# First pass of an attention kernel: the make-up difference issued as two single matmuls behind two sums

**Trace summary.** One profiled execution on the slowest core, in us unless ns is written; L12 is line 12 of the kernel. 1 busy time (PEld: TensorE's weight loads), 2 busy tenths in 40 slices (PEclk: granted clock), 3 DMA queues, 4 the chain that ended last, 5 costly groups with the idle time before them and its releaser, 6 DMA issues.

```text
span 1876.5 us, 26020 instructions; the slowest of 8 cores (1872.4 to 1876.5 us)
## 1 busy us (share of the span) xinstructions
PE 1742.3 (93%) x9314; PEld 874.4 (47%) x9314; DVE 1815.5 (97%) x1946; ACT 1730.5 (92%) x2410; POOL 377.0 (20%) x485
## 2 busy tenths in 40 slices
PE   9999999999999999999999988788888888888888
PEld 6666666654444444444444443333333333333333
DVE  7999999999999999999999989999999999999998
ACT  7888888889999999999999879999999999999997
POOL 3472220012222122222222220000010000000010
PEclk9999999999999999999999989999999999999999
DMA  5000000004444244442444420000000000000000
GB/s 113 1 1 2 1 1 1 1 9 67 68 71 71 50 70 68 67 74 50 72 70 68 77 57 1 1 1 1 1 1 1 1 0 1 1 0 1 1 0 14
DMA packets 43930, 54.20 MB, mean 29 GB/s; under 512 B 4040, under 2 KB 41688, under 8 KB 43736
## 3 DMA queue, kind: packets, MB, share of 16 engines
q0 software_dynamic: 29328, 40.71, 13.2%
q1 hardware_dynamic: 14472, 11.83, 2.9%
HBM read 2.90 MB, written 0.59 MB: 2 GB/s over the span
## 4 chain that ended last, share of the span: by engine, by line
PE 60%; ACT 26%; DVE 7%; issue 7%; POOL 0%; ACTq 0%; DVEq 0%; POOLq 0%
PE ps L496 18%; ACT ps L788 18%; PE ps L433 17%; PE ps L505 16%; DVE negm L879 5%; ACT p_third L788 4%; PE ps L589 2%; ACT p_late L788 2%; PE ps L478 2%; ACT p_early L788 1%; PE ps L611 1%; DVE absd L835 1%; PE ps L633 1%; PE ps L469 0%; PE ps L517 0%
## 5 line engine op out<-in xcount | busy, mean ns | idle before, releaser
L879 DVE TENSOR_REDUCE negm<-ps 128x1 f32<-128x1024 f32 x648 | 740.0, 1215 | 15.1 <-PE ps L589 14.5
L589 PE MATMUL ps<-qs,th 128*128 128x512 f32 x1296 | 480.2, 453 | 117.3 <-ACT ps L788 65.9
L788 ACT ACTIVATE ps<-ps,negm 128x1024 f32<-128x1024 f32 x432 | 470.2, 1088 | 4.6 <-DVE negm L879 4.0
L866 DVE TENSOR_TENSOR psum_p<-p,psum_p 128x1536 f32<-128x1536 f32 (+1 forms) x288 | 434.5, 1557 | 5.5 <-ACT p L729 5.5
L729 ACT ACTIVATE p<-ps 128x1024 f32<-128x1024 f32 x432 | 411.4, 1025 | 25.3 <-PE ps L496 25.3
L835 DVE CUSTOM_DVE_ANT_1 absd<-ps,absd 128x920 f32<-128x920 f32 (+1 forms) x360 | 380.2, 1114 | 16.0 <-PE ps L433 13.8
L433 PE MATMUL ps<-psd,th 128*128 128x460 f32 (+3 forms) x1440 | 375.0, 399 | 2.9 <-DVE part L835 1.8
L589 PEld LDWEIGHTS ps<-qs,th 128*128 128x128 f32 x1296 | 196.7, 191 | 382.6 <-ACT ps L788 228.4
L496 PE MATMUL ps<-th,ph 98*128 98x512 f32 x1296 | 359.6, 412 | 1.7 <-DVE part L835 1.4
L676 ACT ACTIVATE absd<-ps 128x920 f32<-128x920 f32 (+1 forms) x360 | 323.9, 940 | 26.8 <-PE ps L433 12.0
L496 PEld LDWEIGHTS ps<-th,ph 98*128 98x128 f32 x1296 | 226.3, 188 | 177.0 <-ACT p L729 89.4
(11 more groups left out here) (103 smaller groups left out, 917.2 us busy)
## 6 DMA issues: line engine op xcount, KB each, us to landing
q<-p POOLq DMA_DIRECT2D x138, 192.0 KB, 3.0
q<-p_more POOLq DMA_DIRECT2D x69, 192.0 KB, 3.0
x_sb<-x SPq DMA_DIRECT2D x9, 256.0 KB, 6.5
qs<-warm SPq DMA_DIRECT2D x14, 144.0 KB, 2.5
th<-warm SPq DMA_DIRECT2D x1, 1152.0 KB, 14.8
psd<-warm SPq DMA_DIRECT2D x1, 1152.0 KB, 19.9
qs<-warm SPq DMA_DIRECT2D x1, 1152.0 KB, 8.0
qs<-qk SPq DMA_DIRECT2D x6, 192.0 KB, 3.0
```

Of the source, the lines that this page charges most:

```text
L589: mm = nc.tensor.matmul(buffer(r)[:, c, :], th[:, t * 128:(t + 1) * 128], qs[:, at:at + BANK], start=True, stop=True)
L788: nc.scalar.activation(to, scores, ACT.Exp, bias=negm[:, s, n, j:j + 1], accum_out=ssum[:, s, n, j:j + 1]).then_inc(t_exp, 1)
L866: nc.vector.tensor_tensor(total, mine, total, ALU.add).then_inc(p_summed, 1)
L879: nc.vector.tensor_reduce(negm[:, s, n, j:j + 1], buffer(r).rearrange("p a n -> p (a n)"), AX.X, ALU.max, negate=True).then_inc(t_max, 1)
```

**Starting point.**

- measured, median of 3: 1888.6 us (1888.57 to 1889.56)
- profiled execution: 1878.28 us, its span 1876.5 us
- busy over the span: PE 93%, DVE 97%, ACT 92%, POOL 20%
- busy in 200 to 400 us: PE 199.13, DVE 196.03, ACT 177.46 us
- busy in 100 to 200 us: PE 99.16, DVE 97.37, ACT 88.59 us
- L835 (DVE, sum + absolute value, maximum): 360 times, 1114 ns each
- L676 (ACT, absolute value): 360 times, 940 ns each
- L433 (PE, sums and differences): 1440 matmuls, 399 ns each

**Task.**

```python
g, theta, phi = proj(Wg, bg), proj(Wt, bt), proj(Wp, bp)      # 32 channels
scores = jnp.einsum('bcn,bcm->bnm', theta, phi)               # N x N
att = jax.nn.softmax(scores, axis=-1)
y = jnp.einsum('bnm,bcm->bcn', att, g)
x = jnp.einsum('bcn,oc->bon', y, Wo) + bo[None, :, None] + x  # layer 0
...
attn = jax.nn.softmax(jnp.einsum('bnd,bdm->bnm', q, k), axis=-2)
out = jnp.einsum('bcm,bnm->bcn', v, attn) + x                 # layer 1
```

**Modification.** At the third unit after an item (from unit 9 on) no whole second difference is issued any more, only its first matmul ("half"). Its second matmul follows behind the next sum; at that unit, the fourth after the item, a whole further difference follows too, unless an item stands there. The place of each difference in the ring is that of its second part. The semaphore that tells ScalarE of the difference is raised by the second part.

```diff
         for g in range(A_UNITS):
             since = 0 if g in AT_UNIT else since + 1
-            lead = min(A_LEAD - 1 if since < 3 else A_LEAD, 1 + g // 2)
+            lead = min(A_LEAD - 1 if since < 4 else A_LEAD, 1 + g // 2)
             ahead = range(issued, min(g + lead + 1, A_UNITS))
             issued += len(ahead)
             A_ORDER += [("sum", g)] + ([AT_UNIT[g]] if since == 0 else []) + [("diff", k) for k in ahead]
-        RING = [item for item in A_ORDER if item[0] != "sum"]
+            if since == 3 and g >= 3 * A_LEAD and issued < A_UNITS:
+                A_ORDER.append(("half", issued))
+        HALVED = [k for name, k in A_ORDER if name == "half"]
+        RING = [item for item in A_ORDER if item[0] not in ("sum", "half")]
...
-            def half_unit(k, g, banks):
+            def half_unit(k, g, banks, parts=(0, 1)):
                 t, u = a_unit(g)
                 rows = P3 if g < FIRST_TILES * AU else K
-                for c in range(2):
+                for c in parts:
...
-                d = RING.index((name, k))
+                d = RING.index(("diff" if name == "half" else name, k))
                 if d >= 2:
                     pe.wait_ge(d_read, d - 1)
                 banks = ring_banks(d)
-                if name == "diff":
+                if name in ("diff", "half"):
...
-                    mm = half_unit(1, k, banks)
+                    if name == "half":
+                        half_unit(1, k, banks, (0,))
+                        continue
+                    mm = half_unit(1, k, banks, (1,) if k in HALVED else (0, 1))
```

**After the run.** New time over old: 1.009, so slower.

The changed kernel took 1903.8 us (median of 18 runs) against 1889.3 us for the kernel before, measured beside it: ratio 1.009, 95% interval 1.0068 to 1.0111, where 1884.0 us and a gain were forecast. Runs in which a die ran long at a lower granted clock are left out of the ratio. The lowest times are 1888.45 and 1878.18 us, 10.3 us apart.

A forecast was written before the change was run, and what follows sets the result against it. The prediction took VectorE to bound the first pass and summed 5.4 + 1.4 us saved after items, less 2.0 us lost at seven places, to 4.8 us off: 1884.0 us, range 1881.5 to 1887.8.

The forecast's parts named there:

- where the pass is bound: First pass: VectorE sets the time, busy 196 of 200 us from 200 to 400; TensorE matters only when sums come late.
- the seven places: Units 17 to 57 with the next item four units after: shared banks delay the half, 0.3 us lost each, 2 us.
- the strongest way to a loss: Halves hold sums behind ScalarE, 0.7 us uncompensated at seven places, a new 0.2 us wait at others: 1893 us.
- any slowdown: Whole kernel: chance of slower 0.05, against 0.60 for faster by over 0.2% and 0.35 for within 0.2%.
- the size of that loss: At the seven places: sum about 0.7 us later, less waits that fall away; about 0.3 us each, 2 us in all.
- the waits of 0.20 and 0.33 us: Waits around the late sum at the seven places, claimed to fall away with the balance of later work.
- the gain at all other places: After items, sum one matmul earlier, about 0.2 us: 27 items from 110 us save 5.4 us, about seven earlier 1.4.
- waits anyway: At the catching up after an item: the next difference waits 0.30 us for ScalarE anyway.
- What the sum left out: The sum, over the first pass: 5.4 + 1.4 - 2.0 = 4.8 us off; later passes only start earlier.

The follow-up runs named there:

- the second: The unaltered changed kernel measured again beside the kernel before: ratio 1.012 (1.0067 to 1.0172), all four kept runs between 1903.4 and 1904.1 us.
- the third: The unaltered changed kernel measured once more against the kernel before, in one call with two other orders: ratio 1.0033 (1.0002 to 1.0063).

**Why the prediction was wrong.**

A half is the first matmul of a difference that was split in two; a unit is one sum and one maximum; an item is one of the other small products that use the same two-place ring of banks as the differences.

**The main cause.** The first pass became 10.2 us longer (395.6 to 405.8 us), where it was forecast to become 4.8 us shorter. Seven halves make 7.7 us of that. They stand one unit ahead of an item (the items at units 17, 21, 25, 34, 38, 42, 57). The item takes the ring place between the two differences, so the half goes into the banks of the difference issued just ahead of it and waits until ScalarE has read that one. At unit 21 TensorE stood 1.42 us, the sum behind the half came late, and VectorE waited 1.06 us for it. With halves at those seven places alone the pass took 403.3 us and the kernel was 1.0036 times the time of before. With halves everywhere else it took 397.9 us (ratio 1.0012). With all halves at their units, but the second part ahead of the item, so that the half has other banks, it took 397.9 us as well (ratio 1.0006, not told from 1). It is the shared banks, then, and not the later catching up.

**Right: where the pass is bound, and that the seven places lose.** VectorE sets the pass; a late sum costs its full delay. The seven places and their reason, the banks shared with the difference just ahead, were named. As the strongest way to a loss the forecast gave 0.7 us uncompensated at each of them and a new wait of 0.2 us elsewhere, 1893 us in all, and held any slowdown for unlikely (0.05). That is what came in kind; its price for the seven was still too low.

**Wrong: the size of that loss.** The forecast had each sum 0.7 us late and took 0.4 us back, since the waits of 0.20 and 0.33 us around it were to fall away: 0.3 us each, 2 us in all. Measured were 7.7 / 7 = 1.1 us each. The first interval went from about 1.3 to 2.17 us. The profile of before has that delay:

```profile
45.07 0.72 PEld L433 LDWEIGHTS ps<-psd,th 96*128 96x128 f32 x4 [0.38 <-ACT absd L676]
```

These four loads are a difference and the sum behind it. A half that has to wait like the item behind them is let go at 46.11 instead of 45.07 us, and the sum comes behind one load instead of two (0.18 us each): 1.04 - 0.18 = 0.86 us late and not 0.7. The second interval stayed at 1.48 us, so nothing was given back, and 0.12 to 0.23 us came on top two units later. ScalarE idled 1.86 us while TensorE stood and then still had the item and the next differences to read. That this idle time kept the second interval long was not tested. The Trainium skill (PSUM — Partial Sum Buffer, section Engine vs sequencer instructions) says that matmuls start and complete in program order; by that rule a waiting half must hold back the sum behind it, and the trace agrees with its 1.06 us.

**Wrong: the gain at all other places.** The forecast took 0.2 us off each of about 34 items, 6.8 us, for a sum that comes one matmul earlier. The sum did come earlier: the interval of 1.36 us became 1.13. But the next one went from 1.05 to 1.25 and the one after from 1.04 to 1.09. The forecast had seen that the next difference waits 0.30 us for ScalarE, and read it as harmless ("waits anyway"). It was the binding wait: it ended 2.13 us after the same release by VectorE in both kernels, so the sum behind that difference came no earlier. In the kernel before, it was hidden, since VectorE had already lost 0.24 us one unit ahead. Cutting ScalarE's reads behind the items to half their columns, with the matmuls of the changed kernel and their order left alone, took the stretch from unit 60 on from 324.4 to 312.6 us. So there it was ScalarE's reading time, not the number of matmuls that TensorE issues between two sums. The 34 halves elsewhere gave nothing and cost 2.3 us, 1.4 of them at the six places where the next item came five or six units after the last.

**What the sum left out.** The measured 0.9% is 17 us, and the pass at full clock explains 10. Most runs of the changed kernel in the first measurement lie in an upper cluster near 1904 us. In the one profile of such a run two cores had a granted clock of 0.81 early in the pass, and the slower one took 15.1 us more for it. The kernel before has such a cluster only 11 us above its lower one (1889.7 against 1878.8 us). Why the distances differ was not measured: no profile of before lies in its upper cluster. The forecast started from 1888.6 us, a time of that upper cluster, and did not ask why the profiled execution had taken 1878.28 us. How often either kernel falls into it differed from measurement to measurement: the changed kernel in 11 of 13 runs in the first (the kernel before in 8 of 14), in all four in the second (before: 2 of 7) and in two of eleven in the third. In that third one the ratio was 1.0033. Whether the change makes that stretch more frequent stays open.

**What to carry to other kernels.**

When a product is split so that its first part is issued earlier, look up which buffer that part takes at the new place, and who still reads it; an item between the two products of a two-place ring turns "two back" into "the one just issued". When one engine's wait hides behind another's, shortening the first moves the loss to the next unit: follow the second wait in the trace, and compare start-to-start intervals over several units rather than the sum of waits, which here fell by 4.5 us in a stretch that got no shorter. Before counting on time given back behind a stall, read from rows what the engine behind it would have to catch up: here nothing came back.

**What the runs showed of the hardware that was not expected.**

A granted clock that is neither full nor half, in one profile of the changed kernel: 0.81 from 10 to about 173 us, on cores 2 and 3 only, while cores 0 and 1 of the same die had 1.00 there and 0.81 from about 1805 us nearly to the end. On core 3, at five of the seven places the intervals went from 2.17 to 2.40 and from 1.48 to 1.76 us; at the other two, where the clock fell to 0.5 for a moment, they were 2.63 to 2.84 us. At the catching up behind the item at unit 66 they went from 1.09, 1.29 and 1.05 to 1.36, 1.27 and 1.22 us, and intervals away from any item stayed at 1.04 us. In another profile of it the same level came on core 6 in 16 short stretches of 5 to 8 us between 435 and 1092 us. The Trainium skill (TensorE: Matmul & The Clock Gate, section Seeing it yourself) describes a limiter that takes the whole die to 13/16 of 2.4 GHz; the level agrees with the 0.81 here, and the extent does not, as two cores of the die were at 0.81 and two at 1.00 at the same time.
